# A 3x3 conv with dynamic tap weights: the next pair's conv in one block, and VectorE's side work moved beside it

## What was changed

The conv of the next pair is issued in one block of 72 matmuls at step 0; only the first pair keeps its second half at step 5. The drain goes from iterations 2 and 11 to 3 and 12, normalising from 2 to 3, the centre parts from 9 to 3 (in the first pair they stay at 9), eight of the sixteen statistics of an image to iteration 3 and one each to 4 to 11, the channel statistics from 10 to 12. `m12_rest` is at 9 in every pair.

```diff
-DRAIN_AT = 2
-NORMALISE_AT, NORMALISE_LAST_AT = 2, 9
-
-STATS = {2: 4, 3: 1, 4: 1, 5: 1, 6: 1, 7: 1, 8: 1, 9: 6}
-CHAN_AT, DEV_AT, EPS_AT, ROOT_AT = 10, 16, 1, 2
-X_HIGH_AT, X_LOW_AT = 3, 9
-
-X_HIGH_FIRST_AT = 7
+DRAIN_AT = 3
+NORMALISE_AT, NORMALISE_LAST_AT = 3, 9
+
+STATS = {3: 8, 4: 1, 5: 1, 6: 1, 7: 1, 8: 1, 9: 1, 10: 1, 11: 1}
+CHAN_AT, DEV_AT, EPS_AT, ROOT_AT = 12, 16, 1, 2
+X_HIGH_AT, X_LOW_AT, X_LOW_FIRST_AT = 3, 3, 9
+
+X_HIGH_FIRST_AT = (7, 8)
...
-CONV_AT = 5
+
+CONV_FIRST_AT = 5
...
-                    if e == (X_HIGH_FIRST_AT if p == 0 else X_HIGH_AT):
-                        x_high(p + 1, (q + 1) % PAIRS, 0)
-                        x_high(p + 1, (q + 1) % PAIRS, 1)
+                    for b in range(2):
+                        if e == (X_HIGH_FIRST_AT[b] if p == 0 else X_HIGH_AT):
+                            x_high(p + 1, (q + 1) % PAIRS, b)
...
-                if e == X_LOW_AT and not (last and q == PAIRS - 1):
-                    if q != 1 or last:
-                        x_low(p + 1, (q + 1) % PAIRS, 0)
-                        x_low(p + 1, (q + 1) % PAIRS, 1)
-                    if not (q == 1 and e in STATS and not last):
-                        m12_rest(p + 1)
+                if e == (X_LOW_FIRST_AT if p == 0 else X_LOW_AT) and (q != 1 or last) and not (last and q == PAIRS - 1):
+                    x_low(p + 1, (q + 1) % PAIRS, 0)
+                    x_low(p + 1, (q + 1) % PAIRS, 1)
+                if e == M12_AT and not (last and q == PAIRS - 1):
+                    m12_rest(p + 1)
...
-                        if e == X_LOW_AT and c == done + 2:
-                            m12_rest(p + 1)
...
-                                conv_slots(p + 1, (q + 1) % PAIRS, 0, len(slots) // 2)
+                                conv_slots(p + 1, (q + 1) % PAIRS, 0, len(slots),
+                                           i + 1 if q == 2 and not last else None)
...
-                            if e == CONV_AT:
-                                conv_slots(p + 1, (q + 1) % PAIRS, len(slots) // 2, len(slots) // 2,
-                                           i + 1 if q == 2 and not last else None)
+                            if p == 0 and e == CONV_FIRST_AT:
+                                conv_slots(p + 1, (q + 1) % PAIRS, len(slots) // 2, len(slots) // 2)
```

## What the kernel has to compute

```python
def conv_ref(x, w_c1, b_c1, w_c2, b_c2, w_d1, b_d1, w_d2, b_d2, W):   # x: 8 x 256 x 64 x 64, f32
    yc = relu(einsum('bnhw,mn->bmhw', x, w_c1) + b_c1)     # m = 64
    c = einsum('bmhw,nm->bnhw', yc, w_c2) + b_c2
    yd = relu(conv3x3(x, w_d1) + b_d1)                     # 64 channels
    d = einsum('bmhw,km->bkhw', yd, w_d2) + b_d2           # 9 taps
    attn = 1.0 + tanh(d[:, None, :, :, :] + c[:, :, None, :, :])
    return einsum('bnkhw,onk->bohw', patches(x) * attn, W) # 9 patches of 3x3
# _gn: group norm in 32 groups, eps 1e-5
x = x + conv_ref(_gn(x), ...)
```

## Where the time went without the edit

| | |
|---|---|
| time, median of 3 | 2075.02 us |
| profiled execution: its time / its span | 2074.48 us / 2072.7 us |
| TensorE matmul busy | 2037.7 us (98%) |
| VectorE busy | 1792.5 us (86%) |
| ScalarE busy | 1592.4 us (77%) |
| GpSimd busy | 730.6 us (35%) |
| TensorE waiting for others, from 500 to 2000 us | 0.9 us, 5 times |
| one statistic, VectorE (L788) | 681 ns, 128 times |
| one `x_low`, VectorE (L847) | 1701 ns, 48 times |

### One profiled run, no edit

One profiled execution on the slowest core, in us unless ns is written; L12 is line 12 of the kernel. 1 busy time (PEld: TensorE's weight loads), 2 busy tenths in 40 slices (PEclk: granted clock), 3 DMA queues, 4 the chain that ended last, 5 costly groups with the idle time before them and its releaser, 6 DMA issues.

```text
span 2072.7 us, 44834 instructions
## 1 busy us (share of the span) xinstructions
PE 2037.7 (98%) x18262; PEld 872.6 (42%) x18262; DVE 1792.5 (86%) x1853; ACT 1592.4 (77%) x2163; POOL 730.6 (35%) x573
## 2 busy tenths in 40 slices
PE   5999999999999999999999999999999999999999
PEld 2444444444444444444444444444444444444444
DVE  8998888988889888898889988899888998888887
ACT  4877787778787777877787777877777878777776
POOL 3433333333333333433333333433333333333200
PEclk9999999999999999999999999999999999999999
DMA  4211103111031111211113011130111300111101
GB/s 162 107 42 47 47 6 128 42 47 46 27 108 47 42 47 47 88 47 42 47 47 111 23 45 43 47 128 6 47 42 48 127 27 27 47 42 47 47 6 62
DMA packets 33036, 115.83 MB, mean 56 GB/s; under 512 B 3008, under 2 KB 3648, under 8 KB 32576
## 3 DMA queue, kind: packets, MB, share of 16 engines
q1 hardware_dynamic: 32400, 112.83, 15.4%
q10 hardware_dynamic: 432, 0.14, 0.0%
HBM read 71.01 MB, written 33.55 MB: 50 GB/s over the span
## 4 chain that ended last, share of the span: by engine, by line
PE 89%; ACT 6%; DVE 3%; issue 2%; DMA 0%; SPq 0%; ACTq 0%; DVEq 0%
PE acc L1110 65%; PE yp L1134 12%; PE sc L1063 6%; PE sc L1059 2%; ACT t L589 2%; PE yp L1183 1%; PE yp L1110 1%; ACT uh L596 1%; ACT xth L600 1%; DVE ul L892 1%; DVE u L884 1%; PE yp L1193 1%; PE yp L1158 1%; ACT wstage L615 1%; ACT yd L615 0%
## 5 line engine op out<-in xcount | busy, mean ns | idle before, releaser
L589 ACT ACTIVATE t<-sc,vec 128x512 f32<-128x512 f32 x1152 | 715.6, 662 | 405.2 <-PE sc L1063 332.8
L884 DVE SCALAR_TENSOR_TENSOR u<-t,xn 128x1024 f32<-128x1024 f32 x576 | 704.0, 1222 | 243.3 <-ACT t L589 242.7
L1110 PE MATMUL acc<-uh,wh 64*128 64x512 f16 (+1 forms) x4504 | 864.0, 377 | 1.1 <-DVE osb L904 0.2
L1110 PE MATMUL acc<-ul,wh 64*128 64x512 f16 (+1 forms) x4504 | 856.2, 374 | 0.0
L1110 PE MATMUL acc<-uh,wl 64*128 64x512 f16 (+1 forms) x4504 | 856.1, 374 | 0.0
L892 DVE TENSOR_TENSOR ul<-u,uh 128x1024 f16<-128x1024 f32 x576 | 701.6, 1218 | 7.6 <-ACT uh L596 7.6
L596 ACT ACTIVATE uh<-u 128x1024 f16<-128x1024 f32 x576 | 611.9, 1062 | 0.4 <-DVE u L884 0.4
L407 POOL TENSOR_TENSOR xt<-xn 128x512 f32<-128x512 f32 (+1 forms) x242 | 335.8, 1388 | 566.0 <-DVE ul L892 527.7
L412 POOL TENSOR_TENSOR xtl<-xt,xth 128x512 f16<-128x512 f32 x244 | 309.3, 1268 | 508.7 <-DVE ul L892 490.2
L1110 PEld LDWEIGHTS acc<-uh,wh 64*128 64x128 f16 x4504 | 222.2, 94 | 398.1 <-PE acc L1110 152.5
L1110 PEld LDWEIGHTS acc<-uh,wl 64*128 64x128 f16 x4504 | 223.2, 94 | 259.8
(11 more groups left out here) (153 smaller groups left out, 1013.6 us busy)
## 6 DMA issues: line engine op xcount, KB each, us to landing
xraw<-in_x_dram SPq DMA_DIRECT2D x32, 1024.0 KB, 8.8
osb<-in_x_dram SPq DMA_DIRECT2D x32, 1024.0 KB, 5.0
out_dram<-osb SPq DMA_DIRECT2D x31, 1024.0 KB, 4.0
yc<-yc SPq DMA_DIRECT2D x64, 128.0 KB, 2.4
wstage<-in_w_out_dram SPq DMA_DIRECT2D x1, 1280.0 KB, 14.8
osb<-in_w_out_dram SPq DMA_DIRECT2D x1, 1024.0 KB, 16.6
out_dram<-osb SPq DMA_DIRECT2D x2, 512.0 KB, 2.8
uh<-in_w_d_dram SPq DMA_DIRECT2D x1, 576.0 KB, 3.9
```

The costliest lines, as they stand in the source:

```text
L589: nc.scalar.activation(t[:, :, h, :], sc[:, h, :].rearrange("p (r c) -> p r c", c=COLS), ACT.Tanh, bias=vec[:, 2 + h:3 + h]).then_inc(t_do ...
L884: nc.vector.scalar_tensor_tensor(out=u[:, l % 2].rearrange("p (r c) -> p r c", c=COLS), in0=t[:].rearrange("p r h c -> p (r h) c"), scalar ...
L1110: ins = nc.tensor.matmul(sum_of(n)[:, m, :].rearrange("p (r c) -> p r c", c=COLS)[:, rows], w[part, k, h, m * P:(m + 1) * P], v[part, l % ...
```

## On the chip

Run time went up by 6.9%.

The kernel after takes 2219.58 us (median of 5, 2218.10 to 2220.68) against 2075.02 us before: 1.0695 times as long, 95% interval 1.0684 to 1.0707, so 144.6 us slower.

What follows compares the result with a forecast made beforehand. The prediction took TensorE to bound the kernel, 2037.7 us busy of 2072.7. It summed 2075 + 56 (waits for the drain) + 27 (VectorE late) - 6 (merged block) = 2152 us, and predicted 2150 us, range 2118 to 2175.

Steps and rivals of the forecast that it cites:

- the direction and the wait: Slower, chance 0.93; at step 9 TensorE waits at least 1.8 us for the drain in every pair but the last.
- the size: Whole kernel: 2152 us by the sum, given as 2150 us, range 2118 to 2175.
- The step that failed: TensorE's wait at step 9, counted as 31 x 1.8 = 56 us, with no term for the clock.
- The 56 us: Drain moved to iteration 12: tanh 12 ends about with step 8, drains at T+4.0; TensorE waits 1.8 us, 31 times.
- the 27 us: Iterations 4 to 12: statistics delay pair 1 about 3 us, last normalising pair 0 about 2; two thirds of 40 us.
- one block for two: Conv block merged: one layout change less per pair, about 0.1 to 0.2 us, 31 times, saving 3 to 6 us.

## Review

### Why the prediction was wrong

The main cause of the 144.6 us is one placement: the drain of a pair's first half went from VectorE's iteration 11 to 12, behind one more gate and one more low part (1.22 us each). TensorE needs that drain at step 9, before it can start a new sum in the same two banks, and had nothing left to do. With the drain alone put back to iteration 11 the changed kernel took 2094.68 us in place of 2219.58; with the drain alone moved to 12, the kernel before went from 2075.36 to 2175.21 us. The other moves cost 19.3 us with the drain at 11 and 44.4 us with the drain at 12, as there they make some of the waits longer.

- **Right: the direction and the wait.** The prediction said slower, found the drain behind gate 12 and low part 11, saw that only the tap products and channel sums (2.17 us) stand before the wait, and that a TensorE busy for 98% gives nothing back. The waits for the drain are 84.9 us in the trace after, against 0.2 before. The forecast was 31 x 1.8 = 56 us for the wait and 27 us more for VectorE being late, 83 us together.
- **Wrong: the size, 2152 us by the sum and 2175 at the top of the range, against 2219.58.** The step that failed priced a wait of TensorE at its own length and no more; the loss of clock behind it stood in the sum at nothing, and it measured 48.8 us. After 28 of the 31 waits the matmuls ran for a while at half the clock: in one pair TensorE waited 2.96 us, and in the 3.2 us that followed the granted clock was 0.50. Over the span the mean is 0.978, which is 0.022 x 2218.9 = 48.8 us. The sum with this term would have been some 2201 us. With the wait filled by repeated channel sums, the mean clock was 1.000 and the time fell by 42.0 us to 2177.58, though the drain came no sooner. The Trainium skill, "TensorE: Matmul & The Clock Gate", Part 1: The HAM clock gate, says that the gate of the clock is set by how busy TensorE has been recently; the traces here agree, as the same kernel with the gap filled kept the upper level.
- **Right in sum, in part by luck: how long TensorE waits for the drain.** The 56 us stood for the drain's move, the 27 us for the statistics and the last normalising, which were to make pairs 1 and 0 of an image late by some 3 and 2 us. With the drain alone moved, TensorE waited 70.6 us for it; the whole change brought that to 84.9, so that the other moves added 14.3 us. The first term was too small and the second too large; that 83 meets 84.9 is luck. The first was too small in part because it let the tanh of step 12 end with step 8. In the pair with q = 2 ScalarE had other work ahead of it, the hidden layer (0.78 + 0.79 us), a rounding (1.07 us) and two row windows (2.01 us), and that tanh ended at 1321.89 us, 1.8 us after step 8 at 1320.06; this pair waited 3.0 us with the drain alone moved too. The second had the right pairs and too long delays: against the run with the drain alone moved, pair 0 waited 2.6 us in place of 2.1, pair 1 waited 3.0 in place of 1.4, and pairs 2 and 3 as long as there. No run moved the statistics or the normalising alone.
- **Right but small: one block for two.** It takes 7.90 us in place of 8.02, and the step that the second block stood in took 2.70 us in place of the 2.61 of others: 0.21 us a pair, some 6 us over 30 pairs, at the upper end of the 3 to 6 us forecast. In TensorE's busy time it does not show (2040.0 us with the drain put back, 2037.7 before), and no run takes this gain alone. The Trainium skill, "TensorEngine Tiling (Array Packing)", Tiling Modes, has it that a change of tiling mode drains the array; the trace agrees in sign, with about 0.2 us for one entry and exit less.
- **Left out: the other waits of the new placement.** With the drain put back, 2094.68 - 2075.36 = 19.3 us stay. In that run TensorE is idle 2093.4 - 2040.0 = 53.4 us, 18.4 more than the 35.0 before, and the growing waits are those for GpSimd's row windows in the middle of the long block, once in each of seven images (9.0 us, none listed for the kernel before), for tanh ahead of scores (11.9 against 5.8 us) and for the rest of the hidden layer ahead of the tap products (4.0 against 0.8). So the wait inside the long block takes more than the block saves. These waits are read from the two traces; no run took them apart.

The parts add up: putting the drain back took 130.4 - 53.4 = 77.0 us of idle time and 2088.5 - 2040.0 = 48.5 us of slowed matmuls away, 125.5 us between the spans.

### What to carry to other kernels

When work is moved on a helper engine, look first at what the bounding engine needs from it and when: a single-buffered accumulator makes the drain a deadline, and here one iteration past it cost 99.9 us by itself, where the merged block was to bring 3 to 6. One constant that places work in two spots has two deadlines: the drain of the second half stands beside a conv block of 7.90 us and has time (no wait at step 0 in the trace), that of the first half stands beside 2.17 us. And a wait of a busy TensorE is to be priced at more than its length, by what the clock does after it.

### What the hardware showed that was not expected

Waits of mostly 2.4 to 3.0 us per pair, between stretches of nearly unbroken matmuls, were enough for the lower clock: 0.978 in the mean with waits of 84.9 us in all, 0.987 with 70.6 us, 1.000 with 8.4 us. One wait of 2.96 us had no such stretch behind it, so its length alone does not decide. The clock fell as the wait ended or later: in one pair it was 0.99 over the 3.2 us of waiting and 0.50 over the 3.2 us of matmuls behind it; in the pair before, it was still 1.00 over the first 1.8 us of matmuls (1255.0 to 1256.8 us) and 0.51 over the next 3.4. And 2 x 1.42 us of matmuls added to each pair made the kernel 42.0 us faster.
